# Feed-forward of six batches with two token halves on the partitions

## What was changed

For batches 0 to 5 the two partition halves hold two halves of the tokens instead of two halves of the units. The first product writes tokens 0 to 255 with 64 columns of the array to partitions 0 to 63, and tokens 256 to 511 with the other 64 columns to partitions 64 to 127. The units then become 16 pieces of 128x256 instead of 8 of 128x512, each with its own column of weights (four more small tensors are loaded for that). The output product contracts over 64 rows for each token half, in pairs, and writes both halves in one place of the step; the bias product comes first. The orders of ScalarE and VectorE are sorted anew, with 6 units in the step of the product and 10 in the next. Batches 6 and 7 keep the old layout.

```diff
+        def halved(b):
+            return b < B - 2
+
+        def units(b):
+            return INNER if halved(b) else NJ
+
+        def units_before(b):
+            return sum(units(a) for a in range(b))
+
+        def half_unit(u):
+            return relu[u // 2][:, u % 2 * HS:(u % 2 + 1) * HS]
...
+                sp.dma_start(w1h[q, :], W1[:, :]).then_inc(small_in, 16)
+                sp.dma_start(b1h[q, :], b1[:, :]).then_inc(small_in, 16)
+                sp.dma_start(w2h[q, :], W2[:, :]).then_inc(small_in, 16)
+                sp.dma_start(b2h[q, :], b2.rearrange("(m a) -> m a", a=1)).then_inc(small_in, 16)
...
+                if halved(b):
+                    pool.tensor_scalar(acc[b % 2][:, 0:HS], half_unit(0), w2h[:, 0:1], b2h[:, 0:1], ALU.mult,
+                                       ALU.add).then_inc(acc_d, 1)
+                else:
+                    pool.tensor_scalar(acc[b % 2][:, :], relu[0][:, :], w2c[:, 0:1], b2c[:, 0:1], ALU.mult,
+                                       ALU.add).then_inc(acc_d, 1)
...
+            def relus(b, *which):
+                for u in which:
+                    if u == 0:
+                        act.wait_ge(s_pe, b + 1)
+                        if b == 0:
+                            act.wait_ge(rbias, 4)
+                    if b > 0:
+                        act.wait_ge(acc_d, units_before(b - 1) + (u if halved(b) else 2 * u + 1) + 1)
+                    if halved(b):
+                        act.activation(half_unit(u), expand_bank(b, 0)[:, 0:HS], ACT.Relu, bias=relu_bias_h[:, u:u + 1],
+                                       scale=w1h[:, u:u + 1]).then_inc(relu_a, 1)
+                    else:
+                        act.activation(relu[u][:, :], expand_bank(b, 0)[:, :], ACT.Relu, bias=relu_bias[:, u:u + 1],
+                                       scale=w1c[:, u:u + 1]).then_inc(relu_a, 1)
 
             def step(i, live):
                 if live(i - 3):
-                    relus(i - 3, 4)
-                    relus(i - 3, 5)
-                    relus(i - 3, 6)
-                    relus(i - 3, 7)
+                    relus(i - 3, 6, 7)
                 if live(i - 1):
                     round_v(i - 1, 0)
                     exps(i - 1, 0)
+                if live(i - 3):
+                    relus(i - 3, 8, 9)
+                if live(i - 1):
                     exps(i - 1, 1)
+                if live(i - 3):
+                    relus(i - 3, 10)
+                if live(i - 1):
                     round_v(i - 1, 1)
+                if live(i - 3):
+                    relus(i - 3, 11)
+                if live(i - 1):
                     exps(i - 1, 2)
                     round_pt(i - 1, 0)
+                if live(i - 3):
+                    relus(i - 3, 12, 13)
+                if live(i - 1):
                     round_pt(i - 1, 1)
                     exps(i - 1, 3)
+                if live(i - 3):
+                    relus(i - 3, 14, 15)
                 if live(i):
                     modulate(0, i, 0)
                     modulate(0, i, 1)
@@ -506,13 +548,11 @@
                 if live(i):
                     round_t(i, 0)
                 if live(i - 2):
-                    relus(i - 2, 0)
-                    relus(i - 2, 1)
+                    relus(i - 2, 0, 1, 2)
                 if live(i):
                     round_t(i, 1)
                 if live(i - 2):
-                    relus(i - 2, 2)
-                    relus(i - 2, 3)
+                    relus(i - 2, 3, 4, 5)
...
+                    if halved(b):
+                        for h in range(2):
+                            mm = pe.matmul(expand_bank(b, 0)[h * M:(h + 1) * M, 0:HS], win[:, k, h, :],
+                                           h_full[1][:, k, h * HS:(h + 1) * HS], start=(k == 0), stop=(k == KD - 1))
+                    else:
+                        mm = pe.matmul(expand_bank(b, 0)[:, :], win[:, k, :, :].rearrange("p r m -> p (r m)"),
+                                       h_full[1][:, k, :], start=(k == 0), stop=(k == KD - 1))
...
+            def output(b):
+                pe.wait_ge(acc_d, units_before(b + 1))
+                pe.wait_ge(wog_p, b + 1)
+                if b == 0:
+                    pe.wait_ge(ones_set, 1)
+                    pe.wait_ge(bout2_in, 16)
                 if b < B - 3:
                     pe.wait_ge(exp_a, NT * (b + 3))
+                for h in range(2):
+                    for n in range(HALF):
+                        pe.matmul(output_bank(b, h)[:, n * D:(n + 1) * D], ones_rows[:, :], bout_rows[:, b, :],
+                                  start=(n == 0), stop=False)
                 for n in range(HALF):
-                    i = HALF * h + n
-                    dst = output_bank(b, h)[:, n * D:(n + 1) * D]
-                    pe.matmul(dst, acc[b % 2][:, i * P:(i + 1) * P], wog[b % 2][:, :], start=True, stop=False)
-                    mm = pe.matmul(dst, ones_rows[:, :], bout_rows[:, b, :], start=False, stop=True)
-                mm.then_inc(o_pe, 1)
+                    for h in range(2):
+                        dst = output_bank(b, h)[:, n * D:(n + 1) * D]
+                        if halved(b):
+                            q = slice(h * M, (h + 1) * M)
+                            mm = pe.matmul(dst, acc[b % 2][q, n * P:(n + 1) * P], wog[b % 2][q, :],
+                                           start=False, stop=(n == HALF - 1))
+                        else:
+                            i = HALF * h + n
+                            mm = pe.matmul(dst, acc[b % 2][:, i * P:(i + 1) * P], wog[b % 2][:, :],
+                                           start=False, stop=(n == HALF - 1))
+                mm.then_inc(o_pe, 2)
...
-                    output(i - 3, 0)
+                    output(i - 3)
                 if live(i - 2):
                     transpose_x(1, i - 2, 1)
                 if live(i):
@@ -763,8 +818,6 @@
                     hidden(i - 2)
                 if live(i):
                     project_t(i, 1)
-                if live(i - 3):
-                    output(i - 3, 1)
...
-            def accumulate(b, j):
-                n = NJ * b + j
+            def accumulate(b, u):
+                n = units_before(b) + u
                 dve.wait_ge(relu_a, n + 1)
                 dve.wait_ge(acc_d, n)
-                if j == 1:
+                if u == 1:
                     dve.wait_ge(h_full_a[1], KD * (b + 1))
                 running = expand_bank(b, 1)
-                dve.scalar_tensor_tensor((acc[b % 2] if j == NJ - 1 else running)[:, :], relu[j][:, :],
-                                         w2c[:, j:j + 1], (acc[b % 2] if j == 1 else running)[:, :],
-                                         ALU.mult, ALU.add).then_inc(acc_d, 1)
+                last = u == units(b) - 1
+                if halved(b):
+                    dve.scalar_tensor_tensor((acc[b % 2] if last else running)[:, 0:HS], half_unit(u),
+                                             w2h[:, u:u + 1], (acc[b % 2] if u == 1 else running)[:, 0:HS],
+                                             ALU.mult, ALU.add).then_inc(acc_d, 1)
+                else:
+                    dve.scalar_tensor_tensor((acc[b % 2] if last else running)[:, :], relu[u][:, :],
+                                             w2c[:, u:u + 1], (acc[b % 2] if u == 1 else running)[:, :],
+                                             ALU.mult, ALU.add).then_inc(acc_d, 1)
...
                 if live(i - 1):
                     row_max(i - 1, 0)
                 if i == 1:
                     copy_gate_rows()
+                acc_late(6)
                 if live(i - 2):
                     weigh(i - 2, 1)
-                if live(i - 3):
-                    accumulate(i - 3, 4)
+                acc_late(7)
                 if live(i - 1):
                     row_max(i - 1, 1)
-                if live(i - 3):
-                    accumulate(i - 3, 5)
+                acc_late(8)
                 if live(i - 2):
                     token_stats(1, i - 2, 1)
+                acc_late(9)
+                if live(i - 2):
                     aggregate(1, i - 2)
+                acc_late(10)
                 if live(i - 1):
                     row_max(i - 1, 2)
                     low_v(i - 1, 0)
+                acc_late(11)
+                if live(i - 1):
                     low_v(i - 1, 1)
+                acc_late(12)
+                if live(i - 1):
                     row_max(i - 1, 3)
                     low_pt(i - 1, 0)
                 if i == 1:
                     mod_columns(2, 1)
+                acc_late(13)
                 if live(i - 1):
                     low_pt(i - 1, 1)
-                if live(i - 3):
-                    accumulate(i - 3, 6)
+                acc_late(14)
                 if i == 0:
                     low_m(1)
-                if live(i - 3):
-                    accumulate(i - 3, 7)
                 if live(i):
```

(94 more changed lines are left out.)

## What the kernel has to compute

```python
# x: (8, 512, 256); Win: (256, 64); W1, b1, W2: (64, 16); Wout: (64, 256)
h = layernorm(x) * (1 + ca) + sa
x = x + ga * causal_attention(h)
h = layernorm(x) * (1 + cb) + sb
s = einsum('btd,dm->btm', h, Win) + bin_
u = relu(s[..., None] * W1 + b1)          # 16 units of each of the 64 channels
g = einsum('btmh,mh->btm', u, W2) + b2    # weighted sum of the 16 units
x = x + gb * (einsum('btm,md->btd', g, Wout) + bout)
```

## Baseline

| what | before |
| --- | --- |
| time, median of 3 runs (lowest to highest) | 211.34 us (211.15 to 212.25) |
| the profiled execution's own time / its span | 212.13 us / 210.2 us |
| TensorE matmul busy / weight load busy | 188.1 us (89%) / 161.3 us (77%) |
| VectorE busy | 159.7 us (76%) |
| ScalarE busy | 129.1 us (61%) |
| GpSimd busy | 104.4 us (50%) |
| one step of the pipeline: `low_t` of one batch to that of the next | 100.90 to 122.02 us, 21.1 us |
| granted TensorE clock, 60 to 180 us | 1.00 of full speed (2.4 GHz) |

### Its profile

The page is one execution under the profiler, slowest core; times in us unless marked ns, Lnnn a source line. Parts: engine busy times, 40 slices in busy tenths (PEclk is TensorE's granted clock), DMA queues, the critical chain, the costliest instruction groups (busy, mean ns, idle before and its releaser), DMA issues. The chain is left out here.

```text
span 210.2 us, 3685 instructions
## 1 busy us (share of the span) xinstructions
PE 188.1 (89%) x1190; PEld 161.3 (77%) x1190; DVE 159.7 (76%) x398; ACT 129.1 (61%) x252; POOL 104.4 (50%) x141
## 2 busy tenths in 40 slices
PE   5599999999799999999999999999999998984444
PEld 4598898898679788978897879787978796673333
DVE  1313736998579888988898889888988598789982
ACT  2026248306868677667766776677667755699900
POOL 2602630387266728472847274727473426278720
PEclk9999999999999999999999999999999999999955
DMA  6952018004530001400110011001100110000222
GB/s 206 375 135 88 3 53 349 5 3 125 179 103 2 0 3 51 150 0 3 50 50 2 5 50 50 0 3 50 50 5 0 50 53 2 0 0 0 100 100 101
DMA packets 11638, 13.41 MB, mean 64 GB/s; under 512 B 1850, under 2 KB 10970, under 8 KB 11490
## 3 DMA queue, kind: packets, MB, share of 16 engines
q1 hardware_dynamic: 11044, 11.60, 16.3%
q10 hardware_dynamic: 576, 1.59, 2.0%
HBM read 8.96 MB, written 4.23 MB: 63 GB/s over the span
## 5 line engine op out<-in xcount | busy, mean ns | idle before, releaser
L314 POOL TENSOR_TENSOR xs<-xs,y 128x512 f32<-128x512 f32 x16 | 20.6, 1287 | 41.3 <-DVE y L914 41.3
L473 ACT ACTIVATE relu<-D,relu_bias,w1c 128x512 f32<-128x512 f32 x48 | 33.6, 787 | 6.7 <-PE D L703 6.7
L295 POOL TENSOR_SCALAR xn<-xs,negmean,rstd 128x256 f32<-128x256 f32 x60 | 32.9, 563 | 2.5 <-issue 2.2
L849 DVE BATCH_NORM_STATS2 stat<-xs 128x6 f32<-128x256 f32 x60 | 21.6, 410 | 5.8 <-DMA xs<-L_attn_x 4.3
L308 POOL TENSOR_TENSOR h_lo<-h_full,h_hi 128x512 fp32r<-128x512 f32 x8 | 10.2, 1280 | 28.5 <-ACT h_hi L428 28.5
L435 ACT ACTIVATE probs<-B,negmax 128x128 f32<-128x128 f32 (+3 forms) x32 | 16.7, 527 | 12.2 <-DVE negmax L890 12.2
L287 POOL TENSOR_TENSOR rstd<-veps,minus_half 128x4 f32<-128x4 f32 x15 | 15.3, 1019 | 17.7 <-DVE veps L861 17.6
L577 PE MATMUL C<-v_hi,pt_lo 128*128 128x256 f32 x80 | 23.3, 291 | 0.7 <-DVE pt_lo L896 0.7
L579 PE MATMUL C<-v_hi,pt_hi 128*128 128x256 f32 x80 | 22.5, 282 | 0.0
L578 PE MATMUL C<-v_lo,pt_hi 128*128 128x256 f32 x80 | 22.5, 281 | 0.0
L924 DVE SCALAR_TENSOR_TENSOR D<-relu,w2c,D 128x512 f32<-128x512 f32 x30 | 22.4, 745 | 0.1
(11 more groups left out here) (140 smaller groups left out, 537.8 us busy)
## 6 DMA issues: line engine op xcount, KB each, us to landing
xs<-L_attn_x SPq DMA_DIRECT2D x8, 512.0 KB, 3.6
out<-xs SPq DMA_DIRECT2D x14, 256.0 KB, 2.1
gates<-gate_scratch SPq DMA_DIRECT2D x1, 2048.0 KB, 6.7
wmod_sb<-L_wmod ACTq DMA_DIRECT2D x1, 1024.0 KB, 9.0
wmod_sb<-L_wmod ACTq DMA_DIRECT2D x1, 512.0 KB, 5.3
out<-xs SPq DMA_DIRECT2D x4, 128.0 KB, 1.9
wq<-L_attn_WQ SPq DMA_DIRECT2D x1, 256.0 KB, 4.6
wk<-L_attn_WK SPq DMA_DIRECT2D x1, 256.0 KB, 7.8
```

The lines of the kernel that those rows point to most:

```text
L295: pool.tensor_scalar(xn[n][:, i, :], xs[:, b, i, :], negmean[n][:, i:i + 1], rstd[n][:, i:i + 1], ALU.add, ALU.mult).then_inc(xn_p[n], 1)
L314: pool.tensor_tensor(xs[:, b, q, :], xs[:, b, q, :], y[:, q, :], ALU.add).then_inc(x2_p, 1)
L473: act.activation(relu[j][:, :], expand_bank(b, 0)[:, :], ACT.Relu, bias=relu_bias[:, j:j + 1], scale=w1c[:, j:j + 1]).then_inc(relu_a, 1)
L849: dve.bn_stats(stat[n][:, i, :], xs[:, b, i, :]).then_inc(stat_d[n], 1)
```

## Measured

Slower: a run takes 12.7% more time than it did.

The changed kernel takes 238.33 us (median of 4 runs, 236.84 to 240.05) against 211.25 us (4 runs) of the kernel before. The ratio is 1.127, with a 95% interval of 1.120 to 1.134: slower by 27 us.

What follows compares the result with a forecast made beforehand. VectorE and ScalarE were to take over from TensorE, whose saving alone was 8 to 10 us, leaving 1 to 2.5 us over five steps; the tail gave back about 1 us. Predicted 210.4 us, range 207.0 to 214.0.

Steps and rivals of the forecast that it cites:

- The paired tiles halve both products, 1.7 us per batch: TensorE's two products: tiles running side by side save 0.85 us at the first and 0.85 us at the output.
- ScalarE gains 2.2 us and VectorE 1.2 us of work per batch: Added work: 16 relus cost 7.8 instead of 5.6 us; 15 accumulates of 0.43 us replace 7 of 0.75 us.
- VectorE and ScalarE take over and leave a gain of 0.2 to 0.5 us per step: Each step: VectorE about 19.9 busy us of 21.1, TensorE 19.4; gain left 1 to 2.5 us over five steps.
- The ten units between exponentials and modulation could cost a microsecond per step; worst case 214 us: Next batch's modulation: ten units delay it a microsecond per step, with the tail 214 us; chance of slower 0.37.
- The tail takes back 1 us of the gain: Tail: ScalarE and VectorE have ten units of batch 5 left instead of four pairs, giving back about 1 us.

## Review

### Why the prediction was wrong

**Main cause.** The forecast was 210.4 us, the kernel took 238.33. The change lost its own saving by where it put two things. VectorE's last accumulate of a batch (unit 15) went behind the low half of `h` of the next batch (`h_lo`, which VectorE makes and the next projection needs), and the output product, now in one piece, stands on TensorE ahead of that projection. Before, the accumulate came first, and half of the output and the transposes were done by the time the low half was ready; the projection began 1.4 us behind its start. After, TensorE waits for the low half and then the accumulate (12.5 us in five steps), and only then runs output, transposes and projection: from the low half of `h` to that of `t`, which the projection makes, it is 6.2 to 7.8 us instead of 3.7 to 4.6. With only that accumulate exchanged with the low half, the kernel took 220.4 instead of 238.3 us. The old layout with the same two places took 228.2 instead of 212.6 us.

**The second cause** is ten of the sixteen units set between the softmax steps. With the first cause still in place, the way from `t` to the next `h` was 18.7 instead of 16.4 us per step. With these units moved to where ScalarE and VectorE had been idle, and nothing else, it was 16.3 us and the kernel took 226.2 us. With both orders mended it took 215.4 us, 2.7 us more than the kernel before on the same chip.

**What the forecast said, step by step.**
- *The paired tiles halve both products, 1.7 us per batch.* Half right: they do run side by side. By busy time the first product fell from 1.88 to 1.08 us. The output fell from two halves of 1.10 us to 1.74 us in one piece (107.01 to 108.75 us in the trace, at full clock), since its bias part stayed. That is about 1.26 us. By the starts it is less: from the first product to the end of the projection behind it the stretch fell from 3.09 us (99.18 to 102.27) to 2.52 us (110.76 to 113.28). The Trainium skill, "TensorEngine Tiling (Array Packing)", section "Overview", puts two tiles at up to 2x for a dimension of at most 64; the trace agrees in kind, with 1.88/1.08 = 1.74 by busy time at the first product.
- *ScalarE gains 2.2 us and VectorE 1.2 us of work per batch.* ScalarE about right (48.6/96 = 0.51 us per unit against the 0.49 assumed). VectorE was undersized: 0.48 us per unit, not 0.43, or about +1.9 us (15 x 0.48 - 7 x 0.75), and 0.59 us where units follow each other directly.
- *VectorE and ScalarE take over and leave a gain of 0.2 to 0.5 us per step.* This step failed. It added busy times and compared totals (19.9 against 21.1 us). From its rows VectorE's sum is 21.18 x 21.1/24 + 1.2 = 19.8, and TensorE's 23.55 x 21.1/24 - 1.7 = 19.0 instead of 19.4; nothing hangs on either. No engine became full: VectorE fell from 76% to 71% of the span. What grew was a ring of waits: the low half of `h` on VectorE, the projection on TensorE, its rounding on ScalarE, the low half of `t` on VectorE, the softmax, and the next `h`. The runs that change nothing but order moved the time between 238.3 and 215.4 us, so order set its length. With the orders mended, a step is 21.5 to 21.8 us against 21.1, so even then nothing was left over.
- *The ten units between exponentials and modulation could cost a microsecond per step; worst case 214 us.* The place was right, the size was not: 2.3 us per step. Nor does the 214 come out: five steps of a microsecond and a tail of 1 us on 211.34 us make 217 us, unless part of the saving is taken off again, which is not said. The wait of the output behind the low half of `h` was missing from the sum, although both moves stand in the diff.
- *The tail takes back 1 us of the gain.* Wrong: it took 46.9 us before and 47.0 after.

**The clock added to it.** In one step of the changed kernel TensorE ran nothing from 130 to 132 us, ahead of the output, and then (stretch, its length, busy times of PE, PEld, DVE, ACT and POOL, granted clock):

```profile
130.00:132.00 2.00, 0.00 (x0) 0.00 (x0) 1.76 (x4) 1.37 (x3) 1.03 (x1) 1.00 0.00 0
132.00:134.00 2.00, 1.97 (x10) 1.67 (x12) 2.00 (x7) 0.00 (x0) 0.00 (x0) 0.66 0.00 0
134.00:136.00 2.00, 2.00 (x9) 1.30 (x8) 1.42 (x3) 0.14 (x1) 1.19 (x1) 0.50 0.00 0
136.00:138.00 2.00, 2.00 (x12) 1.25 (x12) 0.00 (x0) 1.22 (x2) 0.08 (x1) 0.99 0.38 131
```

The granted clock fell to 1.2 GHz (0.50) in just the stretch that had become critical: the output's eight matmuls (`wog`, `acc`) took 2.08 us there, from 132.69 us. Two other steps ran them at full clock:

```profile
107.01 0.75 PE L763 MATMUL B<-bout_rows,ones_rows 128*128 128x256 f32 x4 [1.36 <-DVE acc L977]
107.69 1.13 PE L770 MATMUL B<-wog,acc 64*128 64x256 f32 x8
...
185.09 0.73 PE L763 MATMUL B<-bout_rows,ones_rows 128*128 128x256 f32 x4 [2.79 <-DVE acc L977]
185.76 1.13 PE L770 MATMUL B<-wog,acc 64*128 64x256 f32 x8
```

Three of the five intervals from the low half of `h` to that of `t` are the long ones (7.8 us), and they exceed the one from 105.22 us, with its output at full clock (6.28 us), by about 1.5 us each: an estimate of 4.6 of the 27 us for the clock. It came with the waits, for with unit 15 exchanged the clock stayed at 1.00 from 60 to 164 us. But a wait ahead of the output does not settle it: TensorE stood idle 2.77 us in the step where the clock fell and 2.79 us at 185.09, where it did not.

### What to carry to other kernels

In a pipeline whose engines run fixed lists, a saving on the busiest engine can be lost whole, as here, if the rings of waits through the other lists are not followed once around: for each instruction that moves, ask what stands ahead of it in its own list, and who waits for it on the other side. Here small producers cost least where their engine had been idle, and the last producer of a result was better placed ahead of an instruction that itself waits, at a small price (3.3 us against the 12.5 it saved, with the late units moved). If a new layout comes with a new order, try the new order on the old layout too; that one run shows how much of the time is the order's.

### What the runs showed of the hardware

- An accumulate in PSUM (128x256) that directly follows the one it adds to starts 0.59 us after it: with both orders mended, five stand from 115.38 to the sixth at 118.33 us, 2.95/5. An instruction of another kind starts 0.39 to 0.40 us behind an accumulate (118.33 to 118.73). Two of the same kind and size that do not depend on each other (`y`, 0.85 us for two of 0.47, at 99.53 us before) start 0.38 us apart. So a run of dependent small units costs about 0.2 us more for each than their pace among other instructions shows.
- VectorE's `h_lo` took 1.34 us where GpSimd made its own half at the same time, and 0.68 us where GpSimd was done (118.73 us, GpSimd's from 117.28 to 118.54, with both orders mended). In the changed kernel GpSimd's ran from 129.77 us, and VectorE's, from 130.24 to 131.58, ended 0.55 us behind it:

```profile
129.77 1.26 POOL L330 TENSOR_TENSOR h_lo<-h_full,h_hi 128x512 fp32r<-128x512 f32 x1 [3.12 <-ACT h_hi L454]
```

The Trainium skill, "Advanced Engine Details and Errata", section "Miscellaneous Facts", says that GpSimd shares a read and a write interface with VectorE and conflicts with VectorE's instructions that have two SBUF inputs, as `h_lo` has. The two durations agree with that.
